# Zero rows of the expert lists written by GpSimd's indexed transfers instead of SyncE's, and SyncE's stores of block results moved one block later

## The chip, the cores and the metric

The kernel runs on one core of one Trainium2 chip. The metric is the device time of one execution in microseconds (us). PE is TensorE, DVE VectorE, ACT ScalarE, POOL GpSimd and SP SyncE; a Q behind such a name is that engine's own instruction stream (waits, register work, the issue of transfers).

## The reference

A gated cross-attention block, and behind it a gated mixture-of-experts block, for 32 batches of 128 tokens with 128 features, everything in f32:

```python
x = x + tanh(g_xattn) * attention(layernorm(x), ctx)      # 16 heads of 8, 77 context rows
x = x + tanh(g_ffn) * ffn(layernorm(x))

def ffn(x):
    shared_enc = shared_expert(x)                         # 128 -> 512 -> 128, GELU
    weights = softmax(x @ gW + gb)                        # 15 experts
    topv, topi = top_k(weights, 3)
    gated = (one_hot(topi, 15) * topv[..., None]).sum(-2)
    router_enc = einsum("ebtd,bte->btd", experts(x), gated)   # each 128 -> 256 -> 128, GELU
    return shared_enc + router_enc + x
```

## The kernel before

**Stages.** The 4096 tokens are attended to batch by batch (`t` from 0 to 31, in groups of four). Each token then goes to three of the 15 experts. The tokens are cut into two halves of 2048. For each half there is a DRAM list `xd[h]` (`rows_by_expert`): every expert has an area of 4096 rows in it, and GpSimd's `scatter` writes each token's normalised row to its places, one indexed transfer for 128 rows, 48 a half. Behind the attention stage come 64 blocks of 256 rows (`u` from 0 to 63, 32 a half; every fourth block is a pair of 128-row units of two experts). A block's rows are loaded from the list, transposed, put through its expert's two layers, and stored to `yd[h]` (`outs_by_block`). Last come the shared expert (PE) and GpSimd's `gather`, 96 indexed transfers that fetch the three results of each token, which DVE's `combine` weighs and adds.

**The pads.** An expert's last block is not full. So that the rows behind its last token are zeros, 128 zero rows are written behind it for each of 15 experts and each half, at a place that depends on its count. Before the change SP does that, with one transfer of 64 KB for each expert (`pad_rows`, L414 to L420): it reads the counts of two experts as one word from SBUF (L417), takes it apart in registers, and issues the transfer (L420). The first half's pads stand in SP's program at `t` = 27 and 29 of the attention stage, the second half's among the blocks, 15 in the 12 iterations `u` = 18 to 29.

**The order on each engine** is that in which the code is written. Four programs matter here.

- SP, iteration `u` of the blocks: load the rows of block u+2 (`load_rows`; it waits until PE has transposed block u-2, whose buffer it takes), at every fourth `u` the two weight blocks of a pair (`load_pair_w1`), then store the results of block u-4 (`store_rows`; it waits for DVE's `rows_result` of that block), then pads. The first load of a half (block 0, block 32) waits besides for all scatters and all pads of its half. Block 32's load stands in iteration 30.
- PE, iteration `u`: transpose block u+2 (`turn_rows`, L1556), first layer of u+1 (L1571, L1574 to L1576), second layer of `u` (L1599).
- DVE, iteration `u`: `trail_rows(u + 2)`, `stage(u + 3)`, `rows_result(u)` (L1125, whose start is taken below as the time of block `u`). There are four result buffers, so `rows_result(u)` waits until the store of block u-4 has landed. The routing table of a half is made in four steps by PE and DVE (`table`), for the second half at `u` = 15 to 18.
- POOL: in the attention stage two to three scatters in each `t`, and `pow2`, which DVE's `shift2_of` waits for; among the blocks the last 35 scatters, paced by `xs_lo_ready` (one or two for each block up to u = 26); then the gathers. The first gather waits for the stores of blocks 0 to 31, the 49th for those of blocks 32 to 63.

Of the kernel before, what the change touches and what calls it, by code (L numbers as in the profile page):

```python
# [6 lines left out]
P = 128  # L7
# [10 lines left out]
def flamingo_kernel(nc, x, ctxT, g_xattn, g_ffn, wqT, wkT, wvT, woT, w1_chunks, b1_cols, sW2, w2_experts, b2, sb2,  # L18
# [41 lines left out]
    ROUTE = 8  # L60
    BACK = 14
    TABLE = 6
    PIECES = -(-NCH // 4)
# [16 lines left out]
    with ExitStack() as ctx:  # L80
# [35 lines left out]
        unit_iota = con[:, at + SLOTS:at + SLOTS + NT]  # L116
        spare_words = con[0:1, at + SLOTS + NT:at + SLOTS + NT + 3]
        after_r = sb("after_r", [P, P], F32R)
        ones_r = sb("ones_r", [P, P], F32R)
# [5 lines left out]
        tanh_g = sb("tanh_g", [P, 2])  # L125
        zeros = sb("zeros", [P, 4 * D])

# [38 lines left out]
        block_words = sb("block_words", [1, 2 * NW, 3], I32)  # L166
        pad_count = sb("pad_count", [1, EP])
        pad_pair = sb("pad_pair", [1, EP], I32)
        moved = sb("moved", [P, 2, 3, E])
# [63 lines left out]
        pads_ready = sem("pads_ready")  # L233
        pads_counted = sem("pads_counted")

# [117 lines left out]
        def _(sp):  # L353
# [58 lines left out]

            pad_words = {}

            def pad_rows(h, e):
                if e % 2 == 0:
                    pad_words[h, e // 2] = sp.value_load(pad_pair[0:1, h * EP // 2 + e // 2:h * EP // 2 + e // 2 + 1], min_val=0, max_val=(1 << 24) - 1)  # L417
                word = pad_words[h, e // 2]
                count = word % AREA if e % 2 == 0 else word // AREA
                sp.dma_start(xd[h][bass.ds(count + e * AREA, P), :], zeros[:, 0:D]).then_inc(pads_in[h], 16)  # L420

            words, unit_pairs, experts = {}, {}, {}

            def load_rows(u):
                half, v = divmod(u, NB)
                if v == 0:
                    sp.wait_ge(table_ready, TABLE * (half + 1))
                    sp.wait_ge(scattered[half], HALF * GB * K * 16)
                    sp.wait_ge(pads_in[half], E * 16)
                    sp.wait_ge(spare_in, 2 * 16)  # L430
                if u == 0:
                    sp.wait_ge(w1_ready, PIECES)
                if v % NX == 0:
                    _, (words[u // NX], pairs, experts[u // NX]) = nc.values_load_multi_w_load_instructions(
                        block_words[0:1, u // NX, :], engines=[mybir.EngineType.SP], min_val=0, max_val=(1 << 24) - 1, skip_runtime_bounds_check_because=WORD_BOUND)
                    unit_pairs[u // NX] = nc.s_assert_within(pairs, 0, (1 << 18) - 1, skip_runtime_bounds_check_because=PAIR_BOUND)
                if u >= NX:
                    sp.wait_ge(turned, u - NX + 1)
                if not paired(u):
                    word = words[u // NX]  # L440
                    code = word % 256 if v % NX == 0 else word // (1 << 8) % 256 if v % NX == 1 else word // (1 << 16)
                    sp.dma_start(x_rows[u % NX], xd[half][bass.ds(code * BLK, BLK), :].rearrange("(p c) d -> p c d", c=BC)).then_inc(rows_in[u % NX], 16)
                    return
                for code, i in ((unit_pairs[u // NX] % 512, 0), (unit_pairs[u // NX] // 512, 1)):
                    sp.dma_start(x_rows[PAIRED][:, i, :], xd[half][bass.ds(code * P, P), :]).then_inc(rows_in[PAIRED], 16)
# [67 lines left out]
            for t in range(B):  # L513
# [16 lines left out]
                if 25 <= t < 28:  # L530
                    load_w2(t - 25)
                if t == 27 or t == 29:
                    sp.wait_ge(pads_ready, 1)
                    for e in range(EP // 2) if t == 27 else range(EP // 2, E):
                        pad_rows(0, e)

# [6 lines left out]
            def store_rows(u):  # L543
# [4 lines left out]
                sp.dma_start(dst, y_rows[u % NY]).then_inc(rows_out[u % NY], 16)  # L548

            for u in range(NX, NU):  # L550
                if u == NX:
                    load_rows(u)
                    load_rows(u + 1)
                if u + 2 < NU:
                    load_rows(u + 2)
                if u % NX == 2:
                    load_pair_w1(u // NX)
                store_rows(u - NY)
                if 18 <= u < 30:
                    sp.wait_ge(pads_ready, 2)  # L560
                    for e in range((u - 18) * E // 12, (u - 17) * E // 12):
                        pad_rows(1, e)
            for u in range(NU - NY, NU):
                store_rows(u)
# [10 lines left out]
        def _(pool):  # L575
            pool.memset(half_pow[:], -0.5)
            pool.memset(pad_count[:], 0.0)
            pool.memset(zeros[:], 0.0).then_inc(zeroed, 1)
# [21 lines left out]
            def scatter(r, first, end):  # L600
# [3 lines left out]
                for m in range(first, end):  # L604
                    nc.gpsimd.indirect_dma_start(xd[half][:, :], bass.IndirectOffsetOnAxis(ap=row_of[:, r, m:m + 1], axis=0),  # L605
                                                 xn2_all[:, r * GB + m // K, :], None).then_inc(scattered[half], 16)

            pool.memset(k_heads[:, 0, 0:2].bitcast(F32), 0.0).then_inc(k_zeroed, 1)
# [23 lines left out]
            for t in range(B):  # L632
# [6 lines left out]
                if o == 2 and g >= 1:  # L639
                    pow2(g - 1)  # L640
                s = r if o == 3 else r - 1
                if s >= 0:
# [29 lines left out]
            while given < len(later):  # L672
# [4 lines left out]
                if u == 1:  # L677
                    pow2(NG - 1)
                u += 1
            given = 0  # L680
# [224 lines left out]
        def _(dve):  # L905
# [149 lines left out]
            def table(h, step):  # L1055
                ps = table_ps
                if step == 0:
                    dve.wait_ge(counted, h + 1)
                    nc.vector.tensor_tensor(pad_count[:, 0:E], ps[0:1, 16:16 + E], expert_base[0:1, :], ALU.subtract).then_inc(pads_counted, 1)
                    dve.wait_ge(pads_counted, h + 1)  # L1060
                    by_pair = pad_count[:].rearrange("a (w k) -> a w k", k=2)
                    nc.vector.scalar_tensor_tensor(pad_pair[:, h * EP // 2:(h + 1) * EP // 2], by_pair[:, :, 1], float(AREA), by_pair[:, :, 0], ALU.mult, ALU.add
                                                   ).then_inc(pads_ready, 1)
                    nc.vector.tensor_copy(counts[:], ps[0:EP, 0:2]).then_inc(counts_out, 1)
                elif step == 1:
                    dve.wait_ge(expanded, h + 1)
                    nc.vector.tensor_tensor(filled[:, 0:2], ps[:, 2:4], floors, ALU.is_gt).then_inc(filled_step, 1)
                    dve.wait_ge(filled_step, h + 1)
# [289 lines left out]
        def _(pe):  # L1358
# [145 lines left out]
            def table(h, step):  # L1504
                ps = table_ps
                if step == 0:
                    pe.wait_ge(route_step, (HALF * (h + 1) - 1) * ROUTE + 8)
                    nc.tensor.matmul(ps[0:2, 16:16 + EP], ones_r[:, 0:2], seen[:, h, :], start=True, stop=True)
                    nc.tensor.matmul(ps[0:EP, 0:2], seen[:, h, :], ones_r[:, 0:2], start=True, stop=True).then_inc(counted, 1)
# [281 lines left out]
```

## Time and profile before

| | us |
|---|---|
| median of 3 runs | 413.09 |
| lowest, highest | 412.99, 416.5 |
| profiled execution | 411.89 |
| its span, first to last instruction | 410.1 |
| busy in the span: PE, DVE, ACT, POOL | 360.2, 282.3, 261.2, 227.8 |

The profiled execution's own time is 1.8 us over its span, and 1.2 us under the median. Attention takes the first 190 us or so, the blocks run to about 337 us, the gathers to 402 us. A busy share is an average over stages with different limits, so each stage has to be read by itself.

### The profile page before, as it was taken

To read this page: it belongs to the slowest core of one execution; us is meant where nothing else is said; L and a number is where in the kernel's file an instruction comes from. 1 tells how busy PE (TensorE), PEld (TensorE's weight loads), DVE (VectorE), ACT (ScalarE), POOL (GpSimd) and SP (SyncE) were. 2 spreads that over 40 slices of the span, in tenths; PEclk is the share of its full clock that TensorE was granted. 3 is DMA by queue.
4 is the path that set the end of the run, shared out by engine and by line. 5 is a ranking of instruction groups with operands and counts; after the bars stand their busy time and mean duration, and the time that the engine had idled before them with its cause. 6 is when DMAs were issued, how large, how long until landed. Compare 5 with 4: busy or idle time off the path is not lost.

```text
span 410.1 us, 11515 instructions
## 1 busy us (share of the span) xinstructions
PE 360.2 (88%) x3728; PEld 317.9 (78%) x3728; DVE 282.3 (69%) x963; ACT 261.2 (64%) x592; POOL 227.8 (56%) x245
## 2 busy tenths in 40 slices
PE   3479989999999999999999977689999989999920
PEld 1247868787878888787999977679999888999920
DVE  6366877888788888786667765527877541878762
ACT  4338888988979896779665534436665655656200
POOL 6860110166767566565477561005777777777771
PEclk9979999999999999999999999969999999999975
DMA  5658674739373548635476655366777752233331
GB/s 148 160 148 236 202 185 142 178 117 235 121 199 123 166 157 228 214 105 194 119 217 208 188 169 149 116 180 182 218 222 225 211 167 63 77 103 78 104 84 38
DMA packets 62658, 65.35 MB, mean 159 GB/s; under 512 B 9476, under 2 KB 53252, under 8 KB 62600
## 3 DMA queue, kind: packets, MB, share of 16 engines
q1 hardware_dynamic: 55880, 51.26, 43.2%
q0 software_dynamic: 6352, 13.02, 11.0%
q8 instruction: 31, 0.51, 0.5%
q10 hardware_dynamic: 368, 0.34, 0.3%
q14 instruction: 27, 0.22, 0.2%
HBM read 38.48 MB, written 25.76 MB: 157 GB/s over the span
## 4 chain that ended last, share of the span: by engine, by line
PE 55%; POOL 11%; DVE 8%; SPq 7%; issue 7%; DMA 7%; ACT 3%; POOLq 0%; DVEq 0%; ACTq 0%
PE psum L1599 10%; POOL k_heads L667 9%; PE psum L1432 8%; PE psum L1449 6%; PE psum L1412 3%; PE psum L1571 3%; DVE max_cols L952 3%; PE psum L1556 3%; POOL q_stack L667 2%; PE psum L1574 2%; PE psum L1575 2%; PE psum L1576 2%; PE psum L1379 2%; DMA q_stack<-q_split 2%; PE psum L1422 2%
## 5 line engine op out<-in xcount | busy, mean ns | idle before, releaser
L605 POOL DMA_INDIRECT rows_by_expert<-xn_all,row_of x96 | 95.3, 993 | 53.9 <-ACT probs L748 22.9
L851 ACT ACTIVATE probs<-psum,b1c 128x256 f32<-128x256 f32 (+1 forms) x160 | 58.9, 430 | 35.9 <-PE psum L1576 23.7
L748 ACT ACTIVATE probs<-psum 77x512 f32<-77x512 f32 x128 | 68.9, 589 | 3.1 <-PE psum L1432 1.7
L1599 PE MATMUL psum<-w_all,probs 128*128 x512 | 68.9, 278 | 0.3 <-ACT probs L851 0.3
L667 POOL DMA_INDIRECT k_heads<-outs_by_block,back_row x60 | 57.9, 965 | 18.3 <-issue 16.8
L1599 PEld LDWEIGHTS psum<-w_all,probs 128*128 128x128 f32 x512 | 63.7, 195 | 0.7 <-issue 0.5
L952 DVE TENSOR_REDUCE max_cols<-psum 128x4 fp32r<-128x312 f32 x128 | 55.2, 473 | 7.9 <-PE psum L1412 7.5
L1125 DVE TENSOR_TENSOR probs<-psum,probs 128x256 f32<-128x256 f32 (+1 forms) x80 | 28.2, 369 | 40.2 <-PE psum L1599 38.7
L1432 PE MATMUL psum<-q_stack,k_heads 128*77 128x128 f32 x512 | 53.4, 240 | 0.5 <-ACT q_stack L740 0.3
L1432 PEld LDWEIGHTS psum<-q_stack,k_heads 128*77 128x77 f32 x512 | 42.7, 148 | 12.6 <-issue 5.8
L667 POOL DMA_INDIRECT v_pad<-outs_by_block,back_row x24 | 23.8, 991 | 35.6 <-DMA outs_by_block<-probs 28.6
L1412 PE MATMUL psum<-k_heads,q_stack 128*128 128x312 f32 x128 | 38.4, 380 | 5.9 <-DMA q_stack<-q_split 5.5
L1449 PE MATMUL psum<-probs,v_pad 128*32 128x128 f32 x1024 | 34.6, 276 | 0.7 <-ACT probs L748 0.3
L829 ACT ACTIVATE q_parts<-psum 128x256 fp32r<-128x256 f32 x48 | 18.3, 384 | 23.4 <-PE psum L1556 22.4
L1449 PEld LDWEIGHTS psum<-probs,v_pad 128*32 128x32 f32 x1024 | 26.0, 109 | 7.2 <-issue 3.1
L1574 PE MATMUL psum<-q_parts,w_ring 128*128 128x256 f32 x96 | 31.4, 327 | 0.0
L1556 PE MATMUL psum<-ident_sb,w_raw 128*128 128x128 f32 x128 | 25.2, 280 | 6.6 <-DMA w_raw<-rows_by_expert 6.6
L1713 PEld LDWEIGHTS psum<-w_shared,probs 128*128 128x128 f32 x256 | 29.7, 192 | 0.6
L1713 PE MATMUL psum<-w_shared,probs 128*128 128x128 f32 x256 | 29.7, 275 | 0.0
L1412 PEld LDWEIGHTS psum<-k_heads,q_stack 128*128 128x128 f32 x128 | 20.8, 195 | 11.4 <-issue 8.1
L1576 PE MATMUL psum<-q_parts,w_ring 128*128 128x256 f32 x96 | 27.3, 285 | 0.0
L1575 PE MATMUL psum<-q_parts,w_ring 128*128 128x256 f32 x96 | 27.3, 284 | 0.0
(179 smaller groups left out, 755.9 us busy)
## 6 DMA issues: line engine op xcount, KB each, us to landing
outs_by_block<-probs SPq DMA_DIRECT2D x64, 128.0 KB
w_raw<-rows_by_expert SPq DMA_DIRECT2D x48, 128.0 KB
q_stack<-q_split SPq DMA_DIRECT2D x21, 256.0 KB
pair_w<-in_w_chunks SPq DMA_DIRECT2D x32, 128.0 KB
q_split<-q_parts SPq DMA_DIRECT2D x7, 512.0 KB, 3.2
k_heads<-k_split SPq DMA_DIRECT2D x90, 39.0 KB
k_split<-w_all SPq DMA_DIRECT2D x8, 312.0 KB, 2.3
x_all<-in_x SPq DMA_DIRECT2D x8, 256.0 KB, 4.9
```

Of the source, the lines that this page charges most:

```text
L605: nc.gpsimd.indirect_dma_start(xd[half][:, :], bass.IndirectOffsetOnAxis(ap=row_of[:, r, m:m + 1], axis=0), xn2_all[:, r * GB + m // K, :] ...
L667: nc.gpsimd.indirect_dma_start(back[j][:, k * GB + b, :], None, yd[half][:, :], bass.IndirectOffsetOnAxis(ap=back_row[:, j, b * K + k:b * ...
L748: nc.scalar.activation(probs[0:KV, n % 2, hg * 512:(hg + 1) * 512], st_ps[hg % 2][0:KV, :], ACT.Exp, scale=SCALE).then_inc(exp_done, 1)
L851: ins = nc.scalar.activation(hid[u % 2][:, c, i * size:(i + 1) * size], psum[:, 2 + c, i * size:(i + 1) * size], ACT.Gelu, bias=b1c[:, bas ...
L952: nc.vector.tensor_reduce(max_cols[:, n % 2, hg * HQ:(hg + 1) * HQ], s_ps[hg % 2][:, 0:HQ * KP].rearrange("q (h k) -> q h k", h=HQ), AX.X, ...
L1412: nc.tensor.matmul(s_ps[hg % 2][:, 0:HQ * KP].rearrange("q (h k) -> q h k", h=HQ), q_stack[:, g % 2, hg, b * S:(b + 1) * S], k_heads[:, g ...
L1432: ins = nc.tensor.matmul(st_ps[hg % 2][0:KV, hh * S:(hh + 1) * S], k_heads[:, g % 2, hg, hh, b, 0:KV], q_stack[:, g % 2, hg, b * S:(b + 1) ...
L1449: ins = nc.tensor.matmul(a_ps[c * 32:(c + 1) * 32, half * S:(half + 1) * S], v_pad[:, g % 2, at:at + 32], probs[:, n % 2, h * S:(h + 1) * ...
L1556: ins = nc.tensor.transpose(psum[:, u % 2, c * P:(c + 1) * P], x_rows[u % NX][:, c, :], ident_sb[:])
L1574: nc.tensor.matmul(ps, w1_now[u % NX][:, 0, c, :], xs_hi[u % 2], start=True, stop=False)
L1599: ins = nc.tensor.matmul(psum[:, 4 + u % 2 * 2, b * P:(b + 1) * P], hid[u % 2][:, c, b * P:(b + 1) * P], w2_all[:, bass.ds(of[b % len(of)] ...
L1713: ins = nc.tensor.matmul(psum[:, 4 + j % 2 * 2, b * P:(b + 1) * P], hid_s[j % 2][:, c, b * P:(b + 1) * P], w2_shared[:, c, :], start=c == ...
```

## The change

The pads are written by POOL. A lane stands for an eighth of an expert's 128 pad rows: 120 lanes, and four transfers for a half, each of which writes four rows (2 KB) for each lane, 240 KB in all. Their row numbers come from a table `pad_at` of 128x4 that DVE makes with one addition in step 1 of the routing table; the count and the packed words of before (two DVE instructions and a matmul in step 0) are gone. POOL issues the first half's pads one at a time ahead of the scatters of `t` = 27 to 30, and the second half's behind the scatters of `u` = 20 to 23. In SP's program the pads are gone, and iteration `u` stores block u-5 instead of u-4. The constants have four more columns, and the tile `zeros` keeps its size.

```diff
@@ sync
-                if t == 27 or t == 29:
-                    sp.wait_ge(pads_ready, 1)
-                    for e in range(EP // 2) if t == 27 else range(EP // 2, E):
-                        pad_rows(0, e)
...
-                    sp.wait_ge(pads_in[half], E * 16)
+                    sp.wait_ge(pads_in[half], PADS * 16)
...
+            load_rows(NX)
+            load_rows(NX + 1)
             for u in range(NX, NU):
-                if u == NX:
-                    load_rows(u)
-                    load_rows(u + 1)
                 if u + 2 < NU:
                     load_rows(u + 2)
                 if u % NX == 2:
                     load_pair_w1(u // NX)
-                store_rows(u - NY)
-                if 18 <= u < 30:
-                    sp.wait_ge(pads_ready, 2)
-                    for e in range((u - 18) * E // 12, (u - 17) * E // 12):
-                        pad_rows(1, e)
-            for u in range(NU - NY, NU):
+                if u > NX:
+                    store_rows(u - NY - 1)
+            for u in range(NU - NY - 1, NU):
                 store_rows(u)
@@ gpsimd
+            def pad_rows(h, i):
+                pool.wait_ge(pads_ready, h + 1)
+                lanes = E * (BT // BLK)
+                nc.gpsimd.indirect_dma_start(xd[h][:, :], bass.IndirectOffsetOnAxis(ap=pad_at[0:lanes, h * PADS + i:h * PADS + i + 1], axis=0),
+                                             zeros[0:lanes, :], None).then_inc(pads_in[h], 16)
...
+                if TABLE_AT + 1 < t <= TABLE_AT + 1 + PADS:
+                    pad_rows(0, t - TABLE_AT - 2)
...
+                if 20 <= u < 20 + PADS:
+                    pad_rows(1, u - 20)
@@ vector, table step 0, then step 1
-                    nc.vector.tensor_tensor(pad_count[:, 0:E], ps[0:1, 16:16 + E], expert_base[0:1, :], ALU.subtract).then_inc(pads_counted, 1)
...
-                    nc.vector.scalar_tensor_tensor(pad_pair[:, h * EP // 2:(h + 1) * EP // 2], by_pair[:, :, 1], float(AREA), by_pair[:, :, 0], ALU.mult, ALU.add
...
+                    nc.vector.tensor_tensor(pad_at[:, h * PADS:(h + 1) * PADS], ps[:, 2:3].broadcast_to([P, PADS]), pad_steps, ALU.add).then_inc(pads_ready, 1)
```

SP's program in iterations `u` = 18 to 20, before (`w_raw` holds the blocks' rows, `outs_by_block0` is `yd[0]`, ISA rows are register work):

```order
L434 TENSOR_LOAD block_words
L442 ISA [waits turned]
L442 DMA w_raw<-rows_by_expert0 128x256
L452 ISA [waits l1_done]
L452 DMA pair_w1<-in_w1_chunks 128x256
L452 ISA
L452 DMA pair_w1<-in_w1_chunks 128x256
L548 DMA outs_by_block0<-probs 128x256 [waits y_ready]
L417 TENSOR_LOAD pad_pair [waits pads_ready]
L417 ISA x2
L420 ISA
L420 DMA rows_by_expert1<-zeros 128x128
```

The same place now:

```order
L426 TENSOR_LOAD block_words
L434 ISA [waits turned]
L434 DMA w_raw<-rows_by_expert0 128x256
L444 ISA [waits l1_done]
L444 DMA pair_w1<-in_w1_chunks 128x256
L444 ISA
L444 DMA pair_w1<-in_w1_chunks 128x256
L536 DMA outs_by_block0<-probs 128x256 [waits y_ready]
L434 ISA [waits turned]
L434 DMA w_raw<-rows_by_expert0 128x256
```

The word load, the register work and the transfer of the pads are gone, the next load follows the store directly, and the store is that of block 13 where it had been that of block 14.

POOL's program from the third scatter of `t` = 28 to the first of `t` = 30, before (L596 and L598 are `pow2`):

```order
L605 DMA rows_by_expert1<-xn2_all,row_of 65536x128 [waits exp_done] x2
L605 DMA rows_by_expert1<-xn2_all,row_of 65536x128 [waits max_done,exp_done]
L605 DMA rows_by_expert1<-xn2_all,row_of 65536x128 [waits exp_done]
L596 TENSOR_SCALAR var2<-mv2 128x4 [waits xn2_ready,ln2_step]
L598 TENSOR_TENSOR rstd2<-var2,half_pow 128x4 [waits var2_ready]
L605 DMA rows_by_expert1<-xn2_all,row_of 65536x128 [waits exp_done]
```

The same place now, from the pad of `t` = 29:

```order
L594 DMA rows_by_expert0<-zeros,pad_at 65536x128 [waits pads_ready]
L588 DMA rows_by_expert1<-xn2_all,row_of 65536x128 [waits exp_done]
L588 DMA rows_by_expert1<-xn2_all,row_of 65536x128 [waits max_done,exp_done]
L588 DMA rows_by_expert1<-xn2_all,row_of 65536x128 [waits exp_done]
L579 TENSOR_SCALAR var2<-mv2 128x4 [waits xn2_ready,ln2_step]
L581 TENSOR_TENSOR rstd2<-var2,half_pow 128x4 [waits var2_ready]
L594 DMA rows_by_expert0<-zeros,pad_at 65536x128 [waits pads_ready]
L588 DMA rows_by_expert1<-xn2_all,row_of 65536x128 [waits exp_done]
```

Three pads of the first half now stand ahead of this `pow2`, and the fourth behind it, where SP's had been issued by `t` = 29.

## Rows read from the trace of the kernel before

**Rows 1.** Chain that ended last, end of blocks to last gather: start, us, what

```profile
336.92 2.77 DMA outs_by_block<-probs
...
339.94 0.94 POOL k_heads L667
...
401.00 2.51 DMA q_stack<-outs_by_block,back_row
```

**Rows 2.** POOL in order of time: start, us, instruction [idle before <-releaser]

```profile
184.06 1.18 POOL L598 TENSOR_TENSOR rstd<-var,half_pow 128x4 f32<-128x4 f32 x1
...
279.73 1.00 POOL L667 DMA_INDIRECT v_pad<-outs_by_block,back_row  x1 [28.62 <-DMA outs_by_block<-probs]
```

**Rows 3.** DVE in order of time: shift2_of, then the results of blocks 0, 20, 31, 63

```profile
186.20 0.15 DVE L985 SCALAR_TENSOR_TENSOR shift<-mv,rstd 128x4 f32<-128x4 f32 x1
...
197.74 0.42 DVE L1125 TENSOR_TENSOR probs<-psum,probs 128x256 f32<-128x256 f32 x1 [0.21 <-PE psum L1599]
...
240.28 0.42 DVE L1125 TENSOR_TENSOR probs<-psum,probs 128x256 f32<-128x256 f32 x1 [0.47 <-PE psum L1599]
...
275.76 0.49 DVE L1125 TENSOR_TENSOR probs<-psum,probs 128x128 f32<-128x128 f32 x2 [1.46 <-PE psum L1599]
...
336.40 0.49 DVE L1125 TENSOR_TENSOR probs<-psum,probs 128x128 f32<-128x128 f32 x2 [1.17 <-PE psum L1599]
```

**Rows 4.** Windows: stretch, us, busy of PE, PEld, DVE, ACT, POOL, PE clock, DMA share, GB/s

```profile
242.00:264.00 22.00, 16.02 (x132) 15.13 (x132) 11.73 (x32) 9.57 (x26) 4.54 (x5) 1.00 0.53 160
264.00:274.00 10.00, 5.71 (x28) 5.33 (x27) 2.59 (x8) 2.21 (x8) 0.00 (x0) 0.70 0.48 142
274.00:306.00 32.00, 32.00 (x279) 31.93 (x279) 24.08 (x63) 20.21 (x55) 20.17 (x21) 0.99 0.72 209
```

**Rows 5.** SP in order of time: start, us, issues of loads

```profile
181.13 1.62 SPq L442 DMA_DIRECT2D w_raw<-rows_by_expert  x3
...
185.05 0.96 SPq L452 DMA_DIRECT2D pair_w<-in_w_chunks  x2
...
240.07 0.36 SPq L442 DMA_DIRECT2D w_raw<-rows_by_expert  x1
...
251.60 0.35 SPq L442 DMA_DIRECT2D w_raw<-rows_by_expert  x1
...
281.27 0.33 SPq L442 DMA_DIRECT2D w_raw<-rows_by_expert  x1
...
288.87 0.33 SPq L442 DMA_DIRECT2D w_raw<-rows_by_expert  x1
```

**Rows 6.** SP's pad lines, 228 to 262 us: ns min/median/max, first and last start

```profile
L417 SPq TENSOR_LOAD <-pad_pair x8: 271/280/602, 229.5 to 261.7; - x8
...
L420 SPq DMA_DIRECT2D rows_by_expert<-zeros x14: 344/348/919, 230.6 to 261.3; - x14
```

**Rows 7.** Chain that ended last, last pad and load of block 32

```profile
262.49 1.54 DMA rows_by_expert<-zeros
...
265.05 1.88 DMA w_raw<-rows_by_expert
```

**Rows 8.** Scatters, 168.8 to 183.7 us: their ns; POOL idle before them (us, times)

```profile
L605 POOL DMA_INDIRECT rows_by_expert<-xn_all,row_of x9: 954/957/961, 170.6 to 182.7; - x9
...
  ACT probs L748: 5.2, 5
```

**Rows 9.** POOL's direct transfer of 256 KB at 15.3 us: ns, us to landing

```profile
L621 POOL DMA_DIRECT2D q_split<-q_parts x1: 740/740/740, 15.3 to 15.3; - x1
...
DMA to landing us min/median/max: 4.2/4.2/4.2
```

**Rows 10.** PE in order of time, the first block's transpose

```profile
191.12 0.38 PE L1556 MATMUL psum<-ident_sb,w_raw 128*128 128x128 f32 x2
```

**Rows 11.** Load of the experts' biases (L541, at 188.3 us): to landing

```profile
DMA to landing us min/median/max: 4.7/4.7/4.7
```

**Rows 12.** Scatters, 234 to 252 us

```profile
L605 POOL DMA_INDIRECT rows_by_expert<-xn_all,row_of x9: 957/957/1132, 235.8 to 250.2; - x9
```

More of the change, by code:

```diff
@@ L61, in flamingo_kernel @@
     BACK = 14
+    PAD_ROWS = 4
+    PADS = P // (BT // BLK * PAD_ROWS)
     TABLE = 6
@@ L117, in flamingo_kernel @@
         spare_words = con[0:1, at + SLOTS + NT:at + SLOTS + NT + 3]
+        pad_steps = con[:, at + SLOTS + NT + 3:at + SLOTS + NT + 3 + PADS]
         after_r = sb("after_r", [P, P], F32R)
@@ L125, in flamingo_kernel @@
         tanh_g = sb("tanh_g", [P, 2])
-        zeros = sb("zeros", [P, 4 * D])
+        zeros = sb("zeros", [P, PAD_ROWS * D])
         stats1 = sb("stats1", [P, GB, 6])
@@ L166, in flamingo_kernel @@
         block_words = sb("block_words", [1, 2 * NW, 3], I32)
-        pad_count = sb("pad_count", [1, EP])
-        pad_pair = sb("pad_pair", [1, EP], I32)
+        pad_at = sb("pad_at", [P, 2 * PADS], I32)
         moved = sb("moved", [P, 2, 3, E])
@@ L233, in flamingo_kernel @@
         pads_ready = sem("pads_ready")
-        pads_counted = sem("pads_counted")
         zeroed = sem("zeroed")
@@ L411, in load_w1 @@
                 sp.dma_start(w_raw[:, p % 2, 0:ends - p * 4, :], w1_chunks[:, p * 4:ends, :]).then_inc(w_raw_in[p % 2], 16)
[L413 to L420, printed above, removed]
             words, unit_pairs, experts = {}, {}, {}
@@ L576, in _ @@
             pool.memset(half_pow[:], -0.5)
-            pool.memset(pad_count[:], 0.0)
             pool.memset(zeros[:], 0.0).then_inc(zeroed, 1)
@@ L1058, in table @@
                     dve.wait_ge(counted, h + 1)
-                    nc.vector.tensor_tensor(pad_count[:, 0:E], ps[0:1, 16:16 + E], expert_base[0:1, :], ALU.subtract).then_inc(pads_counted, 1)
-                    dve.wait_ge(pads_counted, h + 1)
-                    by_pair = pad_count[:].rearrange("a (w k) -> a w k", k=2)
-                    nc.vector.scalar_tensor_tensor(pad_pair[:, h * EP // 2:(h + 1) * EP // 2], by_pair[:, :, 1], float(AREA), by_pair[:, :, 0], ALU.mult, ALU.add
-                                                   ).then_inc(pads_ready, 1)
                     nc.vector.tensor_copy(counts[:], ps[0:EP, 0:2]).then_inc(counts_out, 1)
@@ L1507, in table @@
                     pe.wait_ge(route_step, (HALF * (h + 1) - 1) * ROUTE + 8)
-                    nc.tensor.matmul(ps[0:2, 16:16 + EP], ones_r[:, 0:2], seen[:, h, :], start=True, stop=True)
                     nc.tensor.matmul(ps[0:EP, 0:2], seen[:, h, :], ones_r[:, 0:2], start=True, stop=True).then_inc(counted, 1)
@@ L1775 @@
     lines = np.broadcast_to(np.concatenate([iota, iota * area]), (P, 2 * experts))
+    pad_rows = 4
+    steps = P // per
+    pad_steps = rows[:, None] % per * steps + np.arange(0, steps, pad_rows)[None]
     of = rows[:, None] // per
     counted = [size * (of < iota[None]), -size * (of <= iota[None]), size * (of == iota[None]), -P * (of < iota[None])]
-    data["consts"] = np.concatenate([after, expert_rows, lines] + counted + [floors, vals, np.broadcast_to(slots, (P, len(slots)))], axis=1).astype(np.float32)
+    data["consts"] = np.concatenate([after, expert_rows, lines] + counted + [floors, vals, np.broadcast_to(slots, (P, len(slots))), pad_steps], axis=1).astype(np.float32)
     nc = bacc.Bacc("TRN2", target_bir_lowering=False, num_devices=1)
```

## The prediction

> **What bounds the kernel now.** I read the chain that ended last from its end. From 339.94 us to 401.00 it is POOL's gathers with nothing between them, then one landing of 2.51 us and a few operations of DVE [rows 1]. Before it stands the landing of the last block's store, 336.92 + 2.77 = 339.69 us. POOL in order of time shows that this is only half of it: the first gather starts at 279.73, after 28.62 us of idleness that a store of a block ended [rows 2], and 96 gathers fill the time from there to 401.94: 122.2 us, 1.27 each. So POOL is saturated from the first gather to the last, and the end is the start of the first gather plus 122.2 plus 8.2 us. The 49th gather begins 0.25 us after the last store has landed: both paths, POOL's and the blocks', end together, and a gain needs both earlier.
>
> What sets the first gather is the store of block 31. DVE's results date the blocks: block 20 at 240.28, 31 at 275.76, 63 at 336.40 [rows 3]. From 31 to 63 a block takes 60.64 / 32 = 1.895 us, from 20 to 31 it takes 35.48 / 11 = 3.23. In the windows PE has no idle time from 274 to 306, but 6.0 us of it from 242 to 264 and 4.3 us from 264 to 274, where its clock falls to 0.70 in the mean as well [rows 4]. That slow stretch is where SP issues the second half's pads. SP needs 11.53 us for four blocks there (240.07 to 251.60), and 7.60 us where it has no pads (281.27 to 288.87) [rows 5]. The chain of this stretch is SP's own instructions nearly throughout, then the landing of the last pad, 1.54 us, and the load of block 32 behind it [rows 7].
>
> **The change, term by term** (on the profiled execution).
>
> *SP without pads, blocks 20 to 31.* A pad costs half a word load of 0.28 us, 0.35 us of issue [rows 6], and register work and gaps that these rows leave out; the quads of rows 5 give at least (11.53 - 7.60) / 5 = 0.79 us for each of five. At the pace of the blocks behind 31, eleven blocks take 20.8 us instead of 35.48: 14.6 less. From below: PE's idle time of 10.3 us alone, plus 0.30 x 5.71 = 1.7 us for the slower clock, is 12.0. I take 14.0, nearer the blocks' own times, because the windows leave out how the layers' steps string out behind a stall. The cover is thin: the 7.60 us that SP takes for four blocks without pads hold some waits of its own, but PE needs 4 x 1.895 = 7.58, so SP has little in hand to make up for a delay.
>
> *First half's pads on POOL.* No row shows an indexed transfer of 2 KB for a lane. From above in fixed cost, a scatter of 128 lanes holds POOL for 0.957 us [rows 8]; a direct transfer of 256 KB holds it for 0.74 [rows 9]. I take 0.96, 1.27 with the gap, as for the gathers. Behind the pads on POOL are queued the scatters and `pow2`, for which DVE waits with `shift2_of`. Among the nine scatters of `t` = 27 to 29 POOL waits 5.2 us for ACT [rows 8], and three pads need 3.8; since a pad doesn't fit every wait, I take a lag of 0.5 us at `pow2`. It ended at 185.24 [rows 2] and is used at 186.20 [rows 3]: covered. If that cover were gone, each us of lag would be a us of the end.
>
> The fourth pad isn't covered. It starts at about 186.0 and lands 2.5 (a gather) to 4.2 us later (256 KB) [rows 1, 9], so at 188.5 to 190.2; I take 189.4, between them. SP's load of block 0 waits for it. From a pad's landing to such an issue it is 265.05 - 264.03 = 1.0 us, and 1.88 to its landing [rows 7]: 192.3. PE wants those rows at 191.12 [rows 10], so it waits 1.2 us. SP's further loads and the pair's weights took from 181.13 to 186.01 [rows 5]; behind them comes the load of the biases, 4.7 us to landing [rows 11], now at 190.4 + 4.9 + 4.7 = 200.0, where block 0's result was made at 197.74 [rows 3]: 2.3 late, or 0.5 if SP issues those loads without waits between. I take **+1.9**, from 0.5 to 3.1.
>
> What the Trainium skill says of this term ("DMA: Bandwidth & Descriptors", "Anatomy of one DMA — SWDGE (gpsimd) path") is a fixed 2.0 us or so for a transfer that GpSimd issues, plus its bytes at 436 GB/s: an estimate from that page is 2.6 us for 240 KB, so 188.6 for the landing, and by it the term would be 1.1. The 4.2 us of rows 9 speaks against so short a landing under traffic.
>
> *Second half's pads on POOL.* Nine scatters stand from 235.8 us to 250.2 [rows 12], paced by the slow blocks. Now 13 transfers follow one another, from about 237.7 (1.9 later): the last is issued 12 x 1.27 = 15.2 us later, at 252.9, and lands at 255.4. Block 20 comes at 242.2 and the others every 1.895 us, so SP is at the load of block 32 when PE has transposed block 28, at about 252. It waits 3.4 us there. Queued behind it on SP are the pair's weights and the store of block 25, issued then at about 257.8 and landed at 260.6 with the 2.77 us of rows 1; block 29's result, which takes that buffer, was due at 259.3. I take **+1.5**, from 0 (SP late anyway) to 4 (the pads cost POOL more).
>
> *Stores one block later.* The store of block u-5 now stands behind a load that waits until block u-2 is transposed. PE does that right behind the second layer of block u-5, so the store comes some 0.5 us later than DVE's result allows, 1.5 where the pair's weights stand between. A result buffer is taken again 7.6 us after its result [rows 5], and a store lands in 2.77: covered by 3 us. The store that gates the first gather is block 31's: **+0.5**, from 0 to 1. In return no load waits behind a store; PE doesn't wait in 274 to 306 [rows 4], so I count nothing for it.
>
> *The rest* (two DVE instructions and a matmul fewer in step 0, one more in step 1, a memset fewer): nothing, since POOL and SP end the stretches that move.
>
> *Behind the first gather* I leave 122.2 + 8.2 us unchanged. The blocks from 31 on keep 60.64 us, so the last store lands about half a us before the 48th gather ends: still together. If block 32's wait slows them further, each us is one of the end: 0 to 2, taken as 0.
>
> Sum: -14.0 + 1.9 + 1.5 + 0.5 = -10.1 us. The span goes from 410.1 to 400.0, the execution from 411.9 to 401.8, and from the median of 413.1 I forecast **403.0**. With the bounds of the terms together the gain is 1.4 to 14.1; the ends need every term at its end at once, so the forecast's own range is 399 to 408.
>
> **Rivals.**
>
> *A. Most of the gain is given back at the halves' starts.* POOL's transfers take the place of SP's pads as what holds the loads of blocks 0 and 32, and SP, with so little in hand, can't make up for it. For: SP's wait at block 32 is 3.4 us already with my numbers. Against: four buffers of rows and of results lie between SP and PE. Price: 3.1 at block 0, 4 at block 32 and 2 more behind it leave 14.0 - 9.6 = 4.4: 408.7.
>
> *B. Slower: a pad costs POOL by rows, not by lanes.* 480 rows of 512 B at a scatter's 0.957 us for 128 would be 3.6 us, 3.9 with the gap. Then three pads delay `pow2` by about 8 us, of which DVE's slack takes 1, and the fourth delays block 0 by 4 more; in the second half four pads and nine scatters need 27 us, so the load of block 32 waits 14 us, of which the buffers hide 4. That is 11 + 10 - 14 = +7: 420. It turns slower from about 2.5 us for a pad. Against: 512 runs of 512 B or 256 of 1 KB moved in 0.74 us of POOL's time [rows 9].
>
> *C. It doesn't do what it says:* the blocks from 20 to 31 are held by the transfers' bytes, which stay the same. The Trainium skill ("Trainium Kernel Development and Optimization", "Key Constraints") puts it so: transfers from all queues run on the same 16 DMA engines, and issuing from several engines saves issue time only. That speaks against the change if bytes bind. But the engines' share is 0.53 in 242 to 264, and 0.72 where PE never waits [rows 4]. Time: 413.
>
> **How the numbers follow.** The forecast has 0.78, A 0.12, B 0.06, C 0.04. A measurement of this kernel can tell about 1% from no change. Faster by over 1% (under 409.0) are the forecast's 0.78 and half of A: 0.84; within 1% the other half of A and C: 0.10; slower B: 0.06. From 398.5 to 409.0 lie nearly all of the forecast and half of A; the rest of A, B, C and a gain above 14.6 stay outside.
>
> **What the profile of the changed kernel would show.** Blocks 20 to 31 at some 1.9 us each, SP's quads at 7.6; pads on POOL at about 0.96 us; the first block's transpose ended by a load, 1 to 2 us late; POOL's transfers unbroken from block 20's rows to the last scatter, and block 32's load right behind; the first gather at about 269.6 and 96 gathers in 122 us. I am wrong if pads cost POOL over 1.5 us, if PE's idle time returns in blocks 29 to 36, or if the 49th gather waits for a store.

## The result, and the profile after

The changed kernel takes 411.11 us (median of 20 runs, 408.17 to 414.32), the kernel before beside it 413.88 (20 runs, 411.4 to 417.41): a ratio of 0.9929, 95% interval 0.9903 to 0.9955. That is 0.7% less, where 2.4% was forecast, and outside the range. The profiled execution took 411.28 us with a span of 409.5; its attention stage ended 2.2 us later than that of before (the first scatter of batch 25 stood at 161.11 us instead of 158.93). Up to that scatter the programs hardly differ (a memset, a matmul, four columns of constants), and kernels with the changed program up to there reach it anywhere between 158.85 us (e7 below) and 161.11, so the 2.2 us are taken off below as not of the change's making. POOL in order of time, that scatter before and now:

```profile
158.93 0.96 POOL L605 DMA_INDIRECT rows_by_expert<-xn_all,row_of  x1 [2.31 <-ACT probs L748]
...
161.11 0.96 POOL L588 DMA_INDIRECT rows_by_expert<-xn_all,row_of  x1 [2.31 <-ACT probs L741]
```

DVE in order of time, the results of blocks 0, 20, 29, 31 and 63, the rows that answer to [rows 3]:

```profile
205.05 0.42 DVE L1114 TENSOR_TENSOR probs<-psum,probs 128x256 f32<-128x256 f32 x1 [0.21 <-PE psum L1587]
...
247.57 0.42 DVE L1114 TENSOR_TENSOR probs<-psum,probs 128x256 f32<-128x256 f32 x1 [0.47 <-PE psum L1587]
...
267.83 0.42 DVE L1114 TENSOR_TENSOR probs<-psum,probs 128x256 f32<-128x256 f32 x1 [3.77 <-DMA outs_by_block<-probs]
...
271.45 0.49 DVE L1114 TENSOR_TENSOR probs<-psum,probs 128x128 f32<-128x128 f32 x2 [0.65 <-PE psum L1587]
...
333.25 0.49 DVE L1114 TENSOR_TENSOR probs<-psum,probs 128x128 f32<-128x128 f32 x2 [1.17 <-PE psum L1587]
```

From block 20 to 31 it is 23.88 us instead of 35.48, and 3.4 of the 23.88 are one stall, ahead of block 29's result. But block 0's result is 7.31 later, 5.1 without the later start, and from block 31's result to the first gather, 278.66, it is 7.21 us where it had been 3.97 [rows 2, 3]. From the first gather to the last one's start it is 121.5, as before (121.3), and the end lies 9.4 behind it instead of 9.1. The sum is -11.6 + 5.1 + 3.2 + 0.2 + 0.3 = -2.8 us, what the medians show.

The windows of PE, columns as in [rows 4], the same three stretches and one behind the start of the blocks:

```profile
196.30:200.00 3.70, 3.37 (x38) 2.33 (x39) 0.85 (x2) 1.14 (x4) 1.75 (x2) 0.60 0.76 202
...
242.00:264.00 22.00, 22.00 (x211) 21.83 (x210) 17.27 (x50) 13.93 (x38) 13.22 (x13) 1.00 0.66 193
264.00:274.00 10.00, 7.27 (x62) 6.88 (x61) 4.15 (x14) 4.25 (x13) 0.00 (x0) 1.00 0.66 184
...
274.00:306.00 32.00, 30.98 (x269) 30.35 (x268) 24.73 (x65) 19.42 (x53) 20.92 (x22) 1.00 0.73 207
```

PE has no idle time left from 242 to 264, where the transfers now take 0.66 of the DMA engines, and 2.7 us of it around block 29. Where the gain goes is in the chain that ended last (start, us, what), at the starts of the two halves:

```profile
188.21 3.47 DMA rows_by_expert<-zeros,pad_at
191.89 1.01 SPq L426
193.84 3.19 DMA w_raw<-rows_by_expert
197.97 1.86 PE psum L1438 x32
...
257.42 1.27 POOL rows_by_expert L588
258.99 3.55 DMA rows_by_expert<-xn_all,row_of
264.74 1.45 DMA pair_w<-in_w_chunks
```

The fourth pad lands 3.47 us after its start, at 191.68, SP reads block 0's word for 1.01 us, and the loads of blocks 0 and 1, issued from 193.18, land only at about 196.3 and at 197.03. (By the Trainium skill, "DMA: Bandwidth & Descriptors", "Anatomy of one DMA — SWDGE (gpsimd) path", the pad's landing would be an estimated 2.6 us; the trace differs, 3.47 here.) In the second half the chain is POOL's own program from 243 us to the last scatter, whose landing the load of block 32 waits for. PE in order of time at the first blocks' transposes, to compare with [rows 10]:

```profile
196.35 0.44 PE L1544 MATMUL psum<-ident_sb,w_raw 128*128 128x128 f32 x2 [2.85 <-DMA w_raw<-rows_by_expert]
197.07 0.69 PE L1544 MATMUL psum<-ident_sb,w_raw 128*128 128x128 f32 x2 [0.28 <-DMA w_raw<-rows_by_expert]
...
197.90 1.94 PE L1438 MATMUL psum<-probs,v_pad 128*32 128x128 f32 x32
```

After the wait of 2.85 us the granted clock is 0.60 in the mean of the 3.7 us that follow (window above), so mostly the lower of the two levels, 1.2 GHz. The same matmuls ahead of the wait and behind it (ns min/median/max):

```profile
L1438 PE MATMUL psum<-probs,v_pad x120: 272/273/297, 174.8 to 190.0; 128*32 128x128 f32 x120
...
L1438 PE MATMUL psum<-probs,v_pad x32: 421/421/423, 197.9 to 199.4; 128*32 128x128 f32 x32
```

SP in order of time (start, us, issues), at block 0's load, at block 32's and at the store of block 31:

```profile
193.18 2.73 SPq L434 DMA_DIRECT2D w_raw<-rows_by_expert  x3
...
198.36 0.42 SPq L529 DMA_DIRECT2D probs<-in_b  x1
...
258.24 0.47 SPq L536 DMA_DIRECT2D outs_by_block<-probs  x1
263.50 0.33 SPq L434 DMA_DIRECT2D w_raw<-rows_by_expert  x1
264.12 1.17 SPq L444 DMA_DIRECT2D pair_w<-in_w_chunks  x2
265.34 0.42 SPq L536 DMA_DIRECT2D outs_by_block<-probs  x1
...
274.83 0.42 SPq L536 DMA_DIRECT2D outs_by_block<-probs  x1
```

SP issues nothing from 258.71 to the load of block 32 at 263.50: it waits 3.8 us for POOL's last pad and last scatter to land, then reads that block's word. Queued behind it are the pair's weights and the store of block 25, at 265.34, and DVE's result of block 29 waits for that store's buffer. Who waited for block results to be stored, 274 to 340 us (us, times):

```profile
  DVE probs L1114: 6.4, 8
```

Behind 274 DVE waits eight times, 6.4 us in all, for a store's landing; before, only the gathers waited for stores there. The pads on POOL in six rows of the trace (ns min/median/max):

```profile
L594 POOL DMA_INDIRECT rows_by_expert<-zeros,pad_at x6: 1010/1018/1115, 181.7 to 254.8; - x6
```

A pad costs POOL 1.02 us, hardly more than a scatter [rows 8].

### The profile page after: what moved, and what is told of

It reads as the page before. It is cut to its first block, busy times and chain, and to the rows that moved or that the text cites. A ratio compares the mean times of both kernels' runs of the same rounds, so it can differ in the third digit from the quotient of the medians.

```text
span 409.5 us, 11376 instructions
## 1 busy us (share of the span) xinstructions
PE 360.7 (88%) x3726; PEld 318.1 (78%) x3726; DVE 281.8 (69%) x961; ACT 261.3 (64%) x592; POOL 236.7 (58%) x252
## 4 chain that ended last, share of the span: by engine, by line
PE 53%; POOL 16%; DVE 8%; DMA 8%; issue 8%; SPq 3%; ACT 2%; ACTq 0%; POOLq 0%; DVEq 0%
POOL k_heads L658 11%; PE psum L1587 9%; PE psum L1421 8%; PE psum L1438 6%; PE psum L1401 4%; DVE max_cols L945 3%; PE psum L1544 3%; POOL q_stack L658 2%; PE psum L1368 2%; PE psum L1562 2%; PE psum L1559 2%; PE psum L1411 2%; POOL rows_by_expert L588 2%; DMA w_raw<-rows_by_expert 2%; PE psum L1563 2%
## 5 line engine op out<-in xcount | busy, mean ns | idle before, releaser
L1587 PE MATMUL psum<-w_all,probs 128*128 x512 | 67.6, 275 | 0.3 <-ACT probs L844 0.3
L1587 PEld LDWEIGHTS psum<-w_all,probs 128*128 128x128 f32 x512 | 62.5, 192 | 0.6 <-issue 0.5
L1401 PE MATMUL psum<-k_heads,q_stack 128*128 128x312 f32 x128 | 38.8, 382 | 6.0 <-DMA q_stack<-q_split 5.7
```

What stands on the lines that cost most here:

```text
L1401: nc.tensor.matmul(s_ps[hg % 2][:, 0:HQ * KP].rearrange("q (h k) -> q h k", h=HQ), q_stack[:, g % 2, hg, b * S:(b + 1) * S], k_heads[:, g ...
L1587: ins = nc.tensor.matmul(psum[:, 4 + u % 2 * 2, b * P:(b + 1) * P], hid[u % 2][:, c, b * P:(b + 1) * P], w2_all[:, bass.ds(of[b % len(of)] ...
```

## The experiments

My theory after the result: the pads left SP and the gain of some 15 us was made, but three things gave most of it back. They are the place of the first half's last pad in POOL's program, that of the second half's, and the stores behind the loads. The rival: the gain was never there, because POOL or the transfers bind as SP had. All kernels were timed in five rounds; the ratio is to the kernel before beside them. Its median was 413.71 beside e1 to e4, 412.19 beside e5 to e7 and 413.78 beside e8 and e9, three times on three chips, so differences across these groups go by the ratios. The times of results and gathers are those of the profiled execution, in which the start of the blocks varies by 2 us and more between kernels that are alike up to there.

| kernel | median us | ratio [95%] | block 0 | 20 to 31 | 31 to first gather |
|---|---|---|---|---|---|
| before | 413.88 | 1 | 197.74 | 35.48 | 3.97 |
| the change | 411.11 | 0.9929 [0.9903, 0.9955] | 205.05 | 23.88 | 7.21 |
| e1: stores back | 407.57 | 0.9879 [0.9838, 0.9921] | 202.65 | 22.79 | 6.93 |
| e2: first pads early | 405.42 | 0.9812 [0.978, 0.9843] | 198.19 | 23.88 | 7.32 |
| e3: second pads early | 408.8 | 0.9902 [0.9863, 0.9941] | 204.25 | 20.70 | 8.13 |
| e4: stores late alone | 414.61 | 1.0018 [0.9991, 1.0044] | 198.26 | 34.57 | 5.94 |
| e5: e1, e2 and e3 | 400.93 | 0.9713 [0.9687, 0.974] | 200.35 | 20.69 | 6.31 |
| e7: e2 and e3 | 403.72 | 0.9789 [0.9745, 0.9832] | 197.61 | 20.70 | 8.30 |
| e6: e5, scatters early | 408.25 | 0.9911 [0.9881, 0.9941] | 198.13 | 22.33 | 5.85 |
| e8: e6, `pow2` first | 404.29 | 0.9775 [0.9746, 0.9804] | 199.38 | 24.61 | 5.91 |
| e9: e5, two stores first | 401.93 | 0.9725 [0.9691, 0.976] | 199.12 | 21.01 | 6.69 |

Counted from the first scatter of batch 25, block 0's result comes after 38.8 us before, 43.9 in the change, 43.2 in e1 and 43.6 in e3. In all the others it is 38.8 or 38.9, but for e5 with 40.2, which lost 1.0 of the 1.4 us ahead of its fourth pad. And in all kernels with late stores (the change, e2, e3, e4, e7) DVE waits for a store's landing, 6.8 to 15.7 us in 7 to 11 waits; in those with the stores in their old place it never does.

**e1, the stores where they were.**

```diff
-                if u > NX:
-                    store_rows(u - NY - 1)
-            for u in range(NU - NY - 1, NU):
+                store_rows(u - NY)
+            for u in range(NU - NY, NU):
```

> The changed kernel with SyncE's stores back in their old place (iteration u stores block u-4), pads still on GpSimd. Theory 1 (the late store of block 31 holds the first gather: 7.2 us from its result to the first gather instead of 4.0): that distance goes back to about 4.5 us, the first gather comes some 2.7 us sooner, and the time is 2 to 3 us under the changed kernel's 411.1, so ratio to before about 0.986. Rival (the stores' place is innocent, the loss stands at the pads alone): as the changed kernel, ratio 0.993.

The ratio falls by 0.5%, some 2 us, though the two intervals just overlap. DVE no longer waits for a store anywhere, and the stall at block 29 is gone from it (a shorter one shows a block later). But the first gather still comes 6.93 us behind block 31's result; the fall that was expected there is a miss. SP, late since block 32's load, issues block 31's store 2.77 us behind the result's start in any case (3.38 in the change, 0.51 before).

**e2, the first half's pads a batch earlier**, so that none stands behind `pow2`.

```diff
-                if TABLE_AT + 1 < t <= TABLE_AT + 1 + PADS:
-                    pad_rows(0, t - TABLE_AT - 2)
+                if TABLE_AT < t <= TABLE_AT + PADS:
+                    pad_rows(0, t - TABLE_AT - 1)
```

> The changed kernel with the first half's four pads one batch earlier (t = 26 to 29 instead of 27 to 30). Theory 1 (the fourth pad, behind pow2 of t = 30, holds the load of block 0 and PE waits 3 us for it, then runs at its lower clock): block 0's load is issued 5 us earlier, PE's wait at the first transpose is gone, and the time is 4 to 5 us under the changed kernel: ratio about 0.982. Rival (those microseconds are hidden further on, since the second half's loads and the gathers end last): ratio 0.993. Second rival (three pads ahead of pow2 become four, and DVE waits for it at t = 30): ratio 0.995 or more.

The ratio falls by 1.2%, 4.8 us: the largest part. PE's first transpose has no wait, its clock is 1.00 from there on, and from it to block 0's result it takes 6.6 us, as before the change, where the changed kernel took 8.7. The window behind e2's first transpose, columns as above:

```profile
191.50:195.50 4.00, 4.00 (x60) 3.63 (x57) 3.63 (x20) 3.79 (x10) 1.64 (x3) 1.00 0.85 308
```

**e3, the second half's pads at blocks 19 to 21**, two at 19.

```diff
-                if 20 <= u < 20 + PADS:
-                    pad_rows(1, u - 20)
+                for i in {19: (0, 1), 20: (2,), 21: (3,)}.get(u, ()):
+                    pad_rows(1, i)
```

> The changed kernel with the second half's pads behind the scatters of u = 19 (two), 20 and 21, where GpSimd waits 2.7 us for block 20's rows, instead of u = 20 to 23. Theory 1 (GpSimd's thirteen transfers in a row hold the load of block 32): the last scatter is issued 2.5 us earlier, block 29's wait for a result buffer falls from 3.8 to about 1.3 us, and the time is 2 to 2.5 us under the changed kernel: ratio about 0.987. Rival (the load of block 32 is held by the landing time under traffic, not by GpSimd's queue): ratio 0.993.

The stall at block 29 is gone and blocks 20 to 31 take 20.70 us, 1.88 each. The last scatter stands 8.7 us behind block 20's result instead of 11.4. But the ratio falls by 0.3% alone, which these intervals don't tell from nothing: with the stores still late, the first gather takes 0.9 us more behind block 31.

**e4, the kernel before with late stores**: the edit of SP's stores, and nothing else of the change.

> The kernel before with the stores moved one block later and nothing else. Theory 1 (the late store costs at the first gather and frees nothing that was bound): blocks 20 to 31 stay at 3.2 us, the first gather comes 1 to 3 us later, ratio 1.002 to 1.007. Rival (loads ahead of stores relieve SyncE where it is the bound): ratio under 0.998.

No difference that can be measured. The first gather comes 2.0 us later behind block 31, and blocks 20 to 31 take 0.9 less. While the pads hold SP, the late stores cost at most 0.4%, although DVE waits for them here too (15.7 us).

**e5, all three undone** (e1, e2 and e3 together), and **e7**, e2 and e3 alone.

> The changed kernel with all three edits at once: first half's pads at t = 26 to 29, second half's at u = 19 (two), 20, 21, stores in their old place. Theory 1 (the gain of about 15 us in blocks 20 to 31 was given back at the loads of blocks 0 and 32 and at the stores, places one behind the other, so that the gains add up): ratio 0.973 to 0.977, 402.5 to 404 us. Rival (they overlap: whichever gate is left open hides what the others gave): ratio 0.981, as with the first pads alone.

> As the run before, but with the stores one block later, as in the changed kernel. Theory 1 (the late stores cost by themselves: a result buffer comes free later, and the store of block 31, which holds the first gather, waits for one more load): 1 to 2.5 us slower than the run before, ratio 0.977 to 0.983. Rival (they cost only beside the long wait at block 32's load, which is shorter here): the same as the run before within half a us.

e5 beats both kernels: 400.93, by the ratios 2.9% under before and 2.2% under the change, where the three alone add up to 1.9%. So the pads on POOL, in other places than the change gave them, are worth what had been forecast for it (403.0), and the rival falls. The difference of e7 and e5, 2.8 us, is what late stores cost once SP has no pads; 2.0 of it lies between block 31 and the first gather. POOL in order of time in e5, `pow2`, the last scatter and the first gather:

```profile
203.20 0.23 POOL L578 TENSOR_SCALAR var<-mv 128x4 f32<-128x4 f32 x1 [5.04 <-DVE mv L970]
...
251.32 0.96 POOL L587 DMA_INDIRECT rows_by_expert<-xn_all,row_of  x1 [0.30 <-issue]
...
269.93 1.14 POOL L657 DMA_INDIRECT v_pad<-outs_by_block,back_row  x1 [17.66 <-DMA outs_by_block<-probs]
```

Between `pow2` and 251.32 there are 37 transfers, 1.29 us apart, with no gap of over 0.36 us: POOL is full here, and SP still waits 1.3 us for the last scatter's landing ahead of block 32's load. That looks like the next limit.

**e6, eleven scatters early.** To ease that limit, the scatters that are ready at block 0 are issued at once, six at block 0 and five at block 1.

```diff
-            while given < len(later):
+            while given < len(later) or u < 22:
...
-                for r, m in later[given:given + (2 if u % 3 == 2 else 1)]:
+                for r, m in later[given:given + (6 if u == 0 else 5 if u == 1 else 2 if u % 3 == 2 else 1)]:
```

> All three edits, and besides the eleven scatters of group 5 issued at u = 0 and 1, where GpSimd is idle for 11 us in all, instead of one or two a block. Theory 1 (what holds block 32's load is when GpSimd ends its queue): the last scatter is issued some 4 us earlier again, the load of block 32 waits for nothing, and 1 to 3 us are gained on the run with the three edits: ratio 0.967 to 0.973. Rival (eleven more transfers beside the first loads of blocks delay block 0 and its neighbours): ratio 0.975 to 0.985.

Slower than e5 by 7.3 us, and neither theory had it. `pow2` of the last group stands behind the eleven on POOL; DVE's shift waits for it, and block 4's result came 6.5 us behind block 3's. Blocks 0 to 20 so take 5.8 us more than in e5; blocks 20 to 31 take 1.6 more, though block 32's load waits for none of POOL's transfers there. DVE in order of time in e6, the shift and what it waited for:

```profile
208.91 0.16 DVE L977 SCALAR_TENSOR_TENSOR shift<-mv,rstd 128x4 f32<-128x4 f32 x1 [4.32 <-POOL rstd L580]
```

**e8, the same with `pow2` ahead**: one scatter at block 0, then `pow2`, then ten.

> All three parts undone as in the fifth kernel (400.93 us, ratio 0.971), and again eleven of the late scatters at blocks 0 and 1 (one at block 0, ten at block 1), but with pow2 ahead of the ten instead of behind them. Theory (what cost the kernel with early scatters 7.3 us was pow2 alone, queued on POOL behind eleven scatters, for which DVE's shift and then PE's layers waited): DVE's shift doesn't wait, block 4 comes about 2 us behind block 3 instead of 6.5, and the time is that of the fifth kernel, 400 to 402, ratio 0.971. Rival (the burst of transfers at the start of the blocks costs by itself, through traffic or the rows' loads that share the DMA engines): the blocks 0 to 20 take over 44 us instead of 42.5 and the time is 404 to 408, ratio 0.98 to 0.99.

The cause of the delay at block 4 is confirmed, and the time is a miss. The shift doesn't wait, block 4 follows block 3 by 2.2 us, and blocks 0 to 20 take 42.57 us (42.54 before): the burst of transfers costs nothing there. But the time is 404.29, by the ratios 0.6% (some 2.6 us) over e5, so `pow2` alone was not the whole of e6's 7.3 us. `pow2` waits for DVE in either kernel, and one scatter fewer is done by then, so POOL's full program ends later, now with a pad, and that pad lands 4.82 us after its start. The chain that ended last in e8, the last pad and block 32's load:

```profile
252.78 4.82 DMA rows_by_expert<-zeros,pad_at
258.63 2.21 DMA w_raw<-rows_by_expert
```

Block 28's result was made at 257.64, so the load of block 32 comes a block late again, and block 30 follows block 29 by 4.88 us. Why this pad takes 4.82 where the first half's took 3.47 was not tried.

**e9, two stores first** in e5: in iterations 34 and 35 of SP's program, the stores of blocks 30 and 31 stand ahead of the loads of the same iteration. Block 31's store so passes the load of block 37 alone; that of block 36 and the pair's weights belong to iteration 34 and still stand before it, which the expectation below has otherwise.

```diff
+                first = u in (NB + 2, NB + 3)
+                if first:
+                    store_rows(u - NY)
...
-                store_rows(u - NY)
+                if not first:
+                    store_rows(u - NY)
```

> The fifth kernel (400.93 us, ratio 0.971), with the stores of blocks 30 and 31 ahead of the loads in their iterations of SP's program, so that neither the loads of blocks 36 and 37 nor the pair's weights stand before block 31's store. Theory (SP's backlog at the start of the second half holds that store): it is issued about 1.4 us earlier, at block 31's result + 1.2 instead of + 2.6, and the first gather comes 4.9 us after block 31's result starts instead of 6.3. The 49th gather, which had some 0.4 us to spare behind the last store, now waits about 1 us for it, so the end gains only 0.4: 400.5, ratio 0.970 (not told from the fifth kernel). Rival 1 (the distance of 6.3 us is the landing of the store under traffic, not its place in SP's program): the first gather stays at 6.0 or more after block 31's result. Rival 2 (the gathers alone set the end): 399.5, ratio 0.9675, without a wait at the 49th gather.

The time isn't told from e5's, and the first gather comes no earlier: 6.69 us behind block 31's result at 262.64. The store is issued 1.8 us behind that result instead of e5's 2.6, and its landing takes longer by more than that. SP and POOL in order of time in e9, the store of block 31 and the first gather:

```profile
264.42 0.43 SPq L536 DMA_DIRECT2D outs_by_block<-probs  x1
...
269.33 1.26 POOL L661 DMA_INDIRECT v_pad<-outs_by_block,back_row  x1 [18.32 <-DMA outs_by_block<-probs]
```

4.9 us from issue to gather here, 3.7 in e5 (266.20 to 269.93). That fits the first rival, a landing among other transfers that SP issues then, with the load of block 36 and two weight blocks directly ahead of it. But it isn't shown: the mean share of the DMA engines is no higher in e9 than in e5 (0.58 from 264 to 269.5 us, 0.60 from 264 to 270), the traffic was not varied, and the store was never put ahead of all these transfers. Why it lands later stays open.

## Why the prediction was wrong, step by step

*What bounds the kernel*: right. The pads in SP's program held blocks 20 to 31. The order of events that the prediction drew at both halves' starts is the one in the trace, and rival A is what came in the main; sizes were off, in A too (408.7 for it, 411.1 measured), and the stores aren't among A's causes. One of the prediction's signs of being wrong showed: PE's idle time returned in blocks 29 to 36, 2.7 us from 264 to 274 and 1.0 from 274 to 306. The bounds of the terms together allow a gain of 1.9 us at the least (12.0 - 3.1 - 4 - 1 - 2; the 1.4 given there doesn't come out of them), and the measured 2.8 lies within; the narrower range of 399 to 408 held that the terms wouldn't all end high at once, and three of them did.

*SP without pads, -14.0*: 20.69 us for the stretch in e5, so -14.8, just over the upper bound of 14.6. Of the two counts, the pace of the later blocks was the right one, and PE's idle time (12.0) too low. e4 shows that the stores' new place has no part in it (34.57).

*First half's pads, +1.9*: +5.1, and this is the term that failed most. The pad's price (1.02 us against 0.96), the fourth pad's start (188.21, against 186.0 + 2.2) and its landing (3.47, against 3.4) were as forecast. The lag at `pow2` was 0.7 us, against 0.5, and covered, as forecast. The step that failed is "1.88 to its landing" for the load behind it: the trace has 1.5 us from the pad's landing, 191.68, to the issue at 193.18, and 3.2 from there to PE's transpose at 196.35, with three loads issued together; the 1.88 was read where one load stood alone [rows 7]. PE's first transpose was 3.0 us late instead of 1.2. (What makes the two longer was not tried.) Then came a step that the prediction lacked: behind that wait PE ran mostly at 1.2 GHz, and with the second wait it took 2.1 us more to block 0's result. The load of the biases, which the prediction had as the last to land, held nobody.

*Second half's pads, +1.5*: +3.4 by the stall ahead of block 29, 3.2 by the stretch without it in e3. The chain named (block 32's load, the pair's weights, store of block 25, buffer of block 29) is exactly that of the trace. The last scatter was issued 11.4 us behind block 20's result, against 10.7; it landed in 3.55 us, against 2.5 taken from a gather at the quiet end of the run; and from landing to issue SP took 1.0, which the prediction had counted at block 0 and not here.

*Stores one block later, +0.5*: the claim "covered by 3 us" failed. It set a store's landing against the time between two uses of a buffer, but not the waits of SP ahead of the issue, which a late block makes longer: DVE waited in the trace where the cover should have been. By e7 against e5 the edit costs 2.8 us (by e1 some 2, less surely). The rest of the 3.2 us at the first gather isn't this edit's: with the stores back, e5 still has 6.31 where before had 3.97. It is nearly all SP's lateness: the store of block 31 is issued 0.51 us behind its result's start before, 3.38 in the change, 2.58 in e5 and 4.32 in e7, and from its issue to the first gather it is 3.46, 3.83, 3.73 and 3.98. The prediction had seen that SP has little in hand (7.60 us for four blocks, where PE needs 7.58), but put no price on it here. SP in order of time, the store of block 31 before and in e5:

```profile
276.27 0.38 SPq L548 DMA_DIRECT2D outs_by_block<-probs  x1
...
266.20 0.38 SPq L536 DMA_DIRECT2D outs_by_block<-probs  x1
```

*Behind the first gather*: the 96 gathers took 122.4 us to the end of the last (400.13 + 0.95), as forecast (122.2), and the 49th didn't wait for a store. *Rival B*: refuted, 1.02 us for a pad. *Rival C*: refuted; the same stretch carried 193 GB/s with 0.66 of the DMA engines instead of 160 with 0.53 [rows 4], and PE had no idle time. (The rule quoted there, from the Trainium skill, "Trainium Kernel Development and Optimization", "Key Constraints", is that issuing from several engines saves issue time only. The trace agrees in that the pads' 960 KB are the same and what was gained is time in SP's program; the issue itself is 0.35 us of the 0.79 or more that a pad took there [rows 6], the rest word loads and register work.)

The chances put 0.78 on the forecast and 0.12 on A. The first half's term and that of the stores left their bounds upwards (3.1 and 1), the second half's stayed within its own (4). The two terms of the pads rested on landings read where fewer transfers were under way, that of the stores on a cover that left out how late SP itself can be.

## What to carry to other kernels

When transfers move to another engine's program, the gain is decided by the place of the last of them there: find who waits for it, and issue it where that engine still has slack, as e2 did with one line for 4.8 us (e3 took away its stall in the same way, but its time alone isn't told from the change). Price a landing by the stretch in which it will happen, not by the nearest quiet row, ask how late the engine that issues a transfer will be, and count what a wait does to PE's clock. In a program that runs in order, a store behind a load that can wait is a wait for everyone who needs the store or its buffer; and before work is pulled ahead in a queue, look for the small operation behind it that another engine needs (`pow2` in e6).

## What the runs showed of the hardware

An indexed transfer of 120 lanes with 2 KB each holds POOL for 1.02 us, hardly more than one of 128 lanes with 512 B (0.96). It landed 3.47 us after its start in one place (3.49 and 3.51 there in e1 and e3) and 4.82 in another, and scatters 3.03 to 3.67 among the blocks' traffic (e3, the change, e2), where the last gather of the run takes 2.5. A wait of 2.85 us on PE was followed by 3.7 us at a mean granted clock of 0.60, in which a matmul took 421 ns instead of 273; in e2, without that wait, the clock stayed at 1.00.
